# Register loads one at a time, the last sums on TensorE, weight splits behind the table: a post-norm attention and MoE layer

## The diff under test

TensorE loads four expert numbers at first and then one for each tile, in the middle of the W2 product, in place of batches of eight. Of the eight late splits two move ahead of the norm of the first sequence, one follows each of the first three sequences, and three move behind the table, where VectorE makes the low parts; GpSimd makes its low parts in four pieces each. GpSimd builds 32 diagonal matrices (128 x 128, the gate on the diagonal) between the gathers of tiles 3 to 7. At the end TensorE sums identity times x1 and diagonal times expert row in PSUM, for two tiles of tokens at a time, in eight transfers instead of four.

```diff
-LOADS = (0, 4, 12, 20, 28, 36, 44, 47)
+LAST_BANKS = (6, 7, 0, 1, 2, 3, 5, 4)
+DIAGONALS = {3: 8, 4: 6, 5: 6, 6: 6, 7: 6}
+LATE_POOL = 5
+LATE_FETCHES = ((3,), (4, 5), (6,), (7,))
 # SyncE
-                for n in range(W_SLOTS + 2 * b, min(W_SLOTS + 2 * b + 2, E // 2)):
+                for n in LATE_FETCHES[b]:
                     late_fetch(n)
+            for d in range(DUOS):       # read-back in eight, and the stores too
+                sp.dma_start(yg[:, 2 * d:2 * d + 2, :, :]..., y_scr[...]).then_inc(yg_in[d], 16)
 # GpSimd
-                pool.tensor_tensor(low, stage, high, ALU.subtract).then_inc(wch_lo, 1)
+                for c in range(FC):
+                    ins = pool.tensor_tensor(low[:, c, :], stage[:, c, :], high[:, c, :], ALU.subtract)
+                ins.then_inc(wch_lo, 1)
             norm_factor(0)
-            for b in range(B):
-                if b + 1 < B:
-                    norm_factor(b + 1)
-                late_low(2 * b)
-                late_low(2 * b + 1)
+            late_low(0)
+            norm_factor(1)
+            late_low(1)
+            late_low(2)
+            norm_factor(2)
+            late_low(3)
+            norm_factor(3)
+            late_low(4)
             for j in range(MOE_TILES):
                 gather(j)
+                for n in range(made_diagonals, made_diagonals + DIAGONALS.get(j, 0)):
+                    ...
+                    pool.tensor_tensor(diagonal[c][:, t, :], ident[:, :], gate[:, t, c:c + 1].to_broadcast([P, P]),
+                                       ALU.mult).then_inc(diag_rdy, 1)
                 if j >= BEHIND:
                     scatter(j - BEHIND)
-                pool.tensor_tensor(yg[:, b, :, 0, :], yg[:, b, :, 0, :], x1[:, QT * b:QT * (b + 1), :], ALU.add)
 # ScalarE
             attention_copy(1)
+            late_high(0)
+            late_high(1)
             for b in range(B):
                 ...
-                for n in (2 * b, 2 * b + 1):
-                    ...
-                    act.copy(high, stage).then_inc(wch_hi, 1)
+                if b + 1 < B:
+                    late_high(b + 2)
             ...                          # the table's parts
+            for n in range(LATE_POOL, E // 2):
+                late_high(n)
 # VectorE, behind the gates
+            late_low(5)
+            late_low(6)
             tokens(0, 0, False)
             tokens(1, 1, False)
+            late_low(7)
             hidden(0, 0)
             ...
+            for d in range(DUOS):        # statistics straight from PSUM, no sums
+                dve.wait_ge(f_sum, d + 1)
+                for i in range(2):
+                    dve.bn_stats(fst[:, 2 * d + i, :], ps[:, LAST_BANKS[d], i * H:(i + 1) * H]).then_inc(f_step, 1)
 # TensorE
-            pe.wait_ge(wch_lo, A_HALVES + E // 2)
             turn_tokens(0)
             ...
-                if j + 2 == len(e) < MOE_TILES:
-                    experts()
+                if j == 0:
+                    pe.wait_ge(wch_lo, A_HALVES + E // 2)
                 def ahead(n):
                     ...
+                    if n == 4 and len(e) < MOE_TILES:
+                        experts(1)
+            for d in range(DUOS):
+                ...
+                for t, dst in sums(d):
+                    pe.matmul(dst, ident[:, :], x1[:, t, :], start=(t % 2 == 0), stop=False, skip_group_check=True)
+            pe.wait_ge(diag_rdy, TT * TOPK)
+            for d in range(DUOS):
+                pe.wait_ge(yg_in[d], 16)
+                for t, dst in sums(d):
+                    for c in range(TOPK):
+                        ins = pe.matmul(dst, diagonal[c][:, t, :], yg[:, t, c, :], start=False, ...)
+                ins.then_inc(f_sum, 1)
```

More of the change, by code:

```diff
@@ L46 @@
 BEHIND = 7
-LOADS = (0, 4, 12, 20, 28, 36, 44, 47)
+DUOS = TT // 2
+LAST_BANKS = (6, 7, 0, 1, 2, 3, 5, 4)
+DIAGONALS = {3: 8, 4: 6, 5: 6, 6: 6, 7: 6}
+FIRST_EXPERTS = 4
 F32 = mybir.dt.float32
@@ L173, in post_norm_moe_layer @@
         hlo = hw[:, 2048:3072].rearrange("p (r n) -> p r n", r=2)
[L175 to L181, removed]
+        diagonal = [v.rearrange("p (t n) -> p t n", n=P) for v in (hold_v[:, 1024:3072], hold_q[:, 2048:4096])]
+        yg = w1[:, 0:E // 2, :].rearrange("p e c -> p (e c)").bitcast(F32).rearrange("p (t k n) -> p t k n", t=TT, k=TOPK)
+        fin = w2[:, 0:E // 4, :].rearrange("p e c -> p (e c)").bitcast(F32).rearrange("p (t n) -> p t n", t=TT)
+        fst = hold_w[:, 0:96].rearrange("p (t c) -> p t c", t=TT)
+        fmv = hold_w[:, 96:128].rearrange("p (t c) -> p t c", t=TT)
+        fve, fsd, frs, fnb = [hold_w[:, 128 + 16 * n:144 + 16 * n] for n in range(4)]
         st = sb("st", [P, QT, 6], F32)
@@ L255, in post_norm_moe_layer @@
         y_out = [sem("y_out0"), sem("y_out1")]
-        yg_in = [sem(f"yg_in{b}") for b in range(B)]
+        yg_in = [sem(f"yg_in{d}") for d in range(DUOS)]
         f_rec = sem("f_rec")
-        f_scaled, f_sum, f_step, fvar, fstd, fnb_rdy, fin_rdy, fin_out = (
-            sem("f_scaled"), sem("f_sum"), sem("f_step"), sem("fvar"), sem("fstd"), sem("fnb_rdy"), sem("fin_rdy"),
+        diag_rdy, f_sum, f_step, fvar, fstd, fnb_rdy, fin_rdy, fin_out = (
+            sem("diag_rdy"), sem("f_sum"), sem("f_step"), sem("fvar"), sem("fstd"), sem("fnb_rdy"), sem("fin_rdy"),
             sem("fin_out"))
-        yidx_rdy, f_first, fwarm = sem("yidx_rdy"), sem("f_first"), sem("fwarm")
+        yidx_rdy, fwarm = sem("yidx_rdy"), sem("fwarm")
         def w1_views(e, buf):
@@ L401, in _ @@
             sp.wait_ge(y_out[1], 16 * (MOE_TILES // 2))
-            for b in range(B):
[L403 to L410, removed]
+            for d in range(DUOS):
+                sp.dma_start(yg[:, 2 * d:2 * d + 2, :, :].rearrange("p i k n -> p i (k n)"),
+                             y_scr[TOPK * 2 * P * d:TOPK * 2 * P * (d + 1), :].rearrange("(i p k) n -> p i (k n)", p=P, k=TOPK)
+                             ).then_inc(yg_in[d], 16)
+            for d in range(DUOS):
+                sp.wait_ge(fin_rdy, d + 1)
+                sp.dma_start(out[2 * P * d:2 * P * (d + 1), :].rearrange("(i p) n -> p i n", p=P),
+                             fin[:, 2 * d:2 * d + 2, :]).then_inc(fin_out, 16)
+            sp.wait_ge(fin_out, 16 * DUOS)
         @block.gpsimd
@@ L497, in scatter @@
                                         ysb[:, j % 2, :], None).then_inc(y_out[j % 2], 16)
+            made_diagonals = 0
             for j in range(MOE_TILES):
                 gather(j)
+                for n in range(made_diagonals, made_diagonals + DIAGONALS.get(j, 0)):
+                    t, c = n // TOPK, n % TOPK
+                    if n == 0:
+                        pool.wait_ge(gate_step, 3)
+                    pool.tensor_tensor(diagonal[c][:, t, :], ident[:, :], gate[:, t, c:c + 1].to_broadcast([P, P]),
+                                       ALU.mult).then_inc(diag_rdy, 1)
+                made_diagonals += DIAGONALS.get(j, 0)
                 if j >= BEHIND:
@@ L504, in _ @@
                 scatter(j)
[L507 to L510, removed]
         @block.scalar
@@ L580, in attention_copy, with late_high @@
                     act.copy(aT[:, c, :], ps[:, c, :]).then_inc(aT_cp, 1)
+            def late_high(n):
+                act.wait_ge(wch_in[n % W_SLOTS], 16 * (TURNS + n // W_SLOTS + 1))
+                act.wait_ge(pv_done, QT * GROUPS)
+                _, stage, (high, _) = w2_views(E // 2 + n, n % W_SLOTS)
+                act.copy(high, stage).then_inc(wch_hi, 1)
             attention_copy(0)
             attention_copy(1)
+            late_high(0)
+            late_high(1)
             for b in range(B):
@@ L599, in _ @@
                     attention_copy(b + 2)
-                for n in (2 * b, 2 * b + 1):
-                    act.wait_ge(wch_in[n % W_SLOTS], 16 * (TURNS + n // W_SLOTS + 1))
-                    act.wait_ge(pv_done, QT * GROUPS)
-                    _, stage, (high, _) = w2_views(E // 2 + n, n % W_SLOTS)
-                    act.copy(high, stage).then_inc(wch_hi, 1)
+                if b + 1 < B:
+                    late_high(b + 2)
             act.wait_ge(gexp_in, B)
@@ L636, in _, with deviation @@
             result(MOE_TILES - 1, 0, True)
[L638 to L642, removed]
-            act.sqrt(warm[:, :], ones_f[:, 0:1]).then_inc(fwarm, 1)
[L646 to L650, removed]
-            deviation(0)
[L653 to L660, removed]
+            act.sqrt(warm[:, :], ones_f[:, 0:1]).then_inc(fwarm, 1)
+            def deviation(d):
+                act.wait_ge(fvar, d + 1)
+                act.sqrt(fsd[:, 2 * d:2 * d + 2], fve[:, 2 * d:2 * d + 2]).then_inc(fstd, 1)
+            deviation(0)
+            for d in range(DUOS):
+                if d + 1 < DUOS:
+                    deviation(d + 1)
+                act.wait_ge(fnb_rdy, d + 1)
+                for i in range(2):
+                    t = 2 * d + i
```

(51 more changed lines are left out.)

## The program it belongs to

```python
x = L0_attn_hidden_states                                   # (4, 512, 256)
x = _layernorm(x + attention(x, w_qkv, w_o))
logits = x @ router_w                                       # (2048, 16)
top_vals, top_ids = jax.lax.top_k(logits, 2)
probs = jax.nn.softmax(top_vals, axis=-1)
for e in range(16):
    h = jax.nn.silu(x @ W1[e]) @ W2[e]                      # 256 -> 512 -> 256
    out = out + combine[:, e:e + 1] * h                     # combine: probs of the chosen two, else 0
return _layernorm(x + out)
```

## Where the time went without the edit

| what | us |
|---|---|
| time, median of 3 (lowest to highest) | 460.68 (459.82 to 461.5) |
| the profiled execution, its own time | 461.12 |
| its span | 458.2 |
| PE, DVE, ACT, POOL busy in the span | 367.4, 247.3, 228.2, 228.3 |
| store of x1 for the third sequence, on the chain | 243.48, took 5.68 |
| first gather issued | 270.29 |
| read-back of the expert rows issued, first of four landed | 422.96, 428.68 |
| last ScalarE work before the last store, end | 454.8 |

### One profiled run, no edit

How to read it: one execution, slowest core, us unless ns; L and a number is a source line. 1 busy time by engine, 2 the same in 40 slices (tenths; PEclk the granted TensorE clock), 3 DMA queues, 4 the chain that set the end, 5 groups by cost and what they waited for, 6 DMA issues and landing times.

```text
span 458.2 us, 9920 instructions
## 1 busy us (share of the span) xinstructions
PE 367.4 (80%) x3627; PEld 263.0 (57%) x3627; DVE 247.3 (54%) x541; ACT 228.2 (50%) x395; POOL 228.3 (50%) x285
## 2 busy tenths in 40 slices
PE   1997889999999999978886339998989898996000
PEld 0564344454545454535776229898989898995000
DVE  3542946677877787721696663333333333331593
ACT  5443046787777777783777132332333233333245
POOL 3000035757676667672467335665656565643140
PEclk9999558999999999999995557999999999999555
DMA  8989603655546535226256102232222232321905
GB/s 275 321 279 272 188 6 94 167 141 156 140 118 186 159 96 151 86 92 182 92 186 183 47 25 79 83 90 84 94 82 93 82 94 74 93 74 51 353 20 177
DMA packets 46530, 60.33 MB, mean 132 GB/s; under 512 B 5082, under 2 KB 36058, under 8 KB 46490
## 3 DMA queue, kind: packets, MB, share of 16 engines
q1 hardware_dynamic: 41978, 47.44, 34.3%
q0 software_dynamic: 4512, 12.33, 8.9%
HBM read 40.78 MB, written 18.74 MB: 130 GB/s over the span
## 4 chain that ended last, share of the span: by engine, by line
PE 66%; DVE 16%; DMA 7%; ACT 4%; issue 3%; SPq 1%; POOL 1%; ACTq 0%
PE ps L1126 14%; PE ps L1139 13%; PE ps L983 9%; PE ps L948 8%; PE ps L969 8%; PE ps L904 5%; DVE m L694 5%; PE ps L951 3%; PE ps L1114 2%; DVE w L883 2%; PE ps L992 2%; DMA hold_q<-maskb 1%; DMA w<-y_scr 1%; DMA x_scr<-hold_q 1%; PE ps L1081 1%
## 5 line engine op out<-in xcount | busy, mean ns | idle before, releaser
L694 DVE TENSOR_REDUCE m<-ps 128x1 f32<-128x512 f32 (+3 forms) x176 | 102.8, 634 | 42.2 <-PE ps L951 42.1
L557 ACT ACTIVATE w<-ps 128x1024 f32<-128x1024 f32 (+1 forms) x64 | 58.4, 915 | 34.9 <-PE ps L969 34.9
L446 POOL TENSOR_SCALAR_AFFINE_SELECT w<-w 128x256 f32<-128x256 f32 x64 | 26.0, 406 | 99.4 <-ACT w L557 99.3
L1139 PE MATMUL ps<-w,wqkv 128*128 x564 | 69.3, 273 | 6.6 <-issue 6.5
L1126 PE MATMUL ps<-hold_q,w 128*128 128x128 bf16 x1128 | 72.9, 223 | 0.0
L849 DVE TENSOR_TENSOR wqkv<-wqkv 128x512 bf16<-128x512 f32 x47 | 32.6, 694 | 74.3 <-ACT wqkv L618 74.3
L488 POOL DMA_INDIRECT hold_v<-x_scr,gidx x47 | 45.6, 971 | 50.1 <-PE ps L1114 34.7
L948 PE MATMUL ps<-w,hold_q 66*128 66x512 bf16 (+3 forms) x256 | 65.1, 324 | 6.4 <-DMA hold_q<-maskb 2.9
L1126 PEld LDWEIGHTS ps<-hold_q,w 128*128 x1128 | 67.2, 100 | 0.0
L1139 PEld LDWEIGHTS ps<-w,wqkv 128*128 128x128 bf16 x564 | 52.9, 98 | 13.3 <-issue 7.4
L618 ACT ACTIVATE wqkv<-ps 128x512 f32<-128x512 f32 x47 | 28.1, 597 | 62.7 <-PE ps L1126 62.7
(11 more groups left out here) (133 smaller groups left out, 474.7 us busy)
## 6 DMA issues: line engine op xcount, KB each, us to landing
hold_w<-W_dram SPq DMA_DIRECT2D x32, 512.0 KB, 4.8
q_scr<-w SPq DMA_DIRECT2D x16, 256.0 KB, 2.6
k_scr<-w SPq DMA_DIRECT2D x16, 256.0 KB, 3.2
hold_q<-q_scr SPq DMA_DIRECT2D x16, 256.0 KB, 3.7
w<-k_scr SPq DMA_DIRECT2D x16, 256.0 KB, 4.5
w<-y_scr SPq DMA_DIRECT2D x4, 1024.0 KB, 9.0
ax<-xT_dram SPq DMA_DIRECT2D x4, 512.0 KB, 7.5
x_scr<-hold_q SPq DMA_DIRECT2D x4, 512.0 KB, 4.2
```

The lines of the kernel that those rows point to most:

```text
L557: act.activation(dst, src, ACT.Exp, scale=1.0 / HD ** 0.5).then_inc(exp_done, 1)
L694: dve.tensor_reduce(m8[:, g % 2, heads[0]:heads[-1] + 1, i], bank, X, ALU.max).then_inc(bank_free, 1)
L1139: ins = pe.matmul(ps[:, 4 + k, 0:H], h[:, k, c * P:(c + 1) * P], blocks[c, r], start=(n == 0), stop=(n == len(terms) - 1))
```

## Expected

TensorE was taken to set the expert loop's pace, at full clock, 2.87 us a tile. Loads, splits, end and diagonals summed as 460.7 - 7.5 - 4 - 9 + 6.5, about 447 us, between 438 and 455.

## Timing with the edit

Faster: a run takes 2.5% less time than it did.

| | kernel before | changed kernel |
|---|---|---|
| time, median (lowest to highest), 4 runs each | 460.25 (459.64 to 461.5) us | 448.88 (448.36 to 449.02) us |
| ratio of the times, with its 95% interval | | 0.9747 (0.9724 to 0.9771) |
| the profiled execution: its own time, its span | 461.12, 458.2 us | 448.36, 446.6 us |
| PE, DVE, ACT, POOL busy in the span | 367.4, 247.3, 228.2, 228.3 us | 389.4, 236.1, 224.2, 231.7 us |

The change makes the kernel 11.4 us faster; 447 us had been forecast. Four points of each trace cut the span into stretches that show where the time went: the first product of the output projection, the issue of the first gather, the end of the last W2 product, and the end.

A forecast was written before the change was run, and what follows sets the result against it.

The forecast's parts named there:

- Loads: Expert loop: batches of eight register loads cost TensorE about 1.3 us plus 0.16 each; single loads should hide, 7.5 us less.
- Splits: Before the table: pieces and three splits fewer take about 2.5 us off, third x1 store meets fewer fetches; 4 us in all.
- Diagonals: Expert loop: 32 diagonals, 14 us ahead of the first scatter, stall tile 4's W2 product about 6 us; 6.5 taken.
- the clock: Expert loop: perhaps some tiles at the lower clock with the stall of about 6 us, together taken as 6.5.
- End: From the read-back: 35.2 us become about 26 with the sums on TensorE, so 9 us less.
- the strongest way to a slower kernel: TensorE's clock falls to half in the final sums, which then take 30 us; with halved loop tiles too, about 465.
- Its other half: Same slower case, expert loop: the stall also halves the clock for several tiles; about 465 with the slow final sums.

## Looking back

### Why the prediction was right, and which of its terms were not

The forecast was 447 us, between 438 and 455, from a sum of four terms; 448.88 was measured. The main cause of the 11.4 us gained is that TensorE loads its expert numbers one at a time, 7.3 us; the moved weight splits made the stretch up to the first gather 3.6 shorter. The new end, with the sums on TensorE, is 10.3 us shorter, but the 32 diagonal matrices that it needs took 9.2 of it back in the expert loop, so that the two nearly cancel: with the old end put back and the diagonals left out, the kernel took 449.96 us. Attention took 0.4 us more, which makes the 11.6 us between the two traces. The number came closer than its terms: the loss by the diagonals was taken 2.7 us too small, the gain at the end 1.3 us too small, and part of one error made up for the other.

**Loads: right.** The prediction read from the kernel before that five batches of eight registers each cost TensorE 1.3 us of issue and 0.16 in the next product, while a batch of three cost at most 0.1, so that the price goes by registers and single loads hide: 7.5 us. With the old end and no diagonals the loop was 7.3 us shorter than before. With the batches back the kernel took 453.96 us, 5.1 more and not 7.5, since the first batch fell into a wait that was there anyway and the lower clock behind that wait happened to last 1.0 us less. By the two batch sizes I estimate a register at (1.47 - 0.09) / 5 = 0.28 us. Single loads also stand in a new place, in the middle of a product, and no run has single loads in the old place or batches in the new. The Trainium skill, "Runtime: NRT & Kernel Launch", section "Instruction fetch mechanics", has about 200 ns a register even in bulk, for loads from HBM. These come from on-chip memory: the trace agrees that the price goes by the register, and has 0.28 us.

**Splits: the size right, the reason in part wrong.** 4 us were forecast: 2.5 of them from cutting GpSimd's long subtractions into pieces, which hold VectorE up less, and from three splits fewer, and the rest from a shorter wait for the third sequence's store of x1. 3.6 came, but the pieces gave hardly any of it. With GpSimd's low parts whole, the new order kept and the diagonals spread over the loop, the stretch up to the first gather was only 0.25 us longer than with pieces, although a four-column subtraction took 1.6 us again in place of 0.17. The hold-ups in the first sequence's routing were real, but next to them TensorE's output projection takes nearly as long, so that taking them away uncovers it. The gain came from the order. ScalarE began the fourth sequence's norm 1.3 us sooner, and the wait for the third store, 1.9 us, went away as forecast: it landed in 3.2 us in place of 5.7. The copy behind both began 32.1 us behind the output projection in place of 35.3. The Trainium skill, "SBUF — State Buffer", section "SBUF: two separate sides", says that a VectorE instruction with two SBUF inputs and a GpSimd instruction that reads SBUF lock each other out for a whole instruction; the traces agree, with 1.6 us behind a piece of 1024 columns and 0.17 to 0.50 behind pieces of 256.

**Diagonals: the mechanism right, the size short.** The prediction said that 32 diagonals ahead of the first scatter make the W2 product of tile 4 wait some 6 us, and took 6.5 with the clock. The wait was 6.3 us, and the clock was the term that was mis-sized: behind the wait TensorE worked for 5.7 us at a granted clock of about 0.5, which cost 2.9 and not 0.5, 9.2 in all. Within the wait errors cancelled. The scatter was issued 24.0 us behind the first gather, not 24.6, and the product could have begun at 21.8, not 21.4; but from the scatter's landing to the product it took 1.7 us that the sum did not have, since ScalarE makes tile 4's Silu behind the copy that waits for the scatter, and VectorE the low part behind the Silu. A diagonal had been taken at 0.45 us; most took 0.36 from one to the next, and the slow ones beside VectorE's work bring the 32 to 13.7 us, 0.43 each. With one diagonal a tile behind the gathers of tiles 8 to 39, and nothing else changed, the kernel took 439.07 us.

**A term that was not in the sum.** The splits moved behind the table run on VectorE just as GpSimd hurries through the diagonals: one diagonal took 1.48 us beside a split. With the old splits back the first gather came 3.2 us later, but GpSimd reached the first scatter 1.4 us sooner behind it, and the kernel took 449.03 us, no more than with the new ones. The clock rose 0.9 us sooner and the end was 1.1 us shorter, neither of which is shown to be of the splits. With the diagonals out of the way, the same edit cost some 3 us (442.13 against 439.07). So beside the early diagonals the moved splits brought nothing to the kernel's time, and 1.4 us of that loss are explained.

**End: right, a little small.** 35.2 us from the read-back were to become 26 (first transfer 4.3, sums 14.9, statistics and scaling 3.3, store 3.4); they became 25.0 (3.9, 15.1 with one wait for a transfer, 3.4, 2.6). Of what the old end cost, some 4.3 us were four VectorE sums that took 5.84 us beside GpSimd's additions, where the same four took 1.58 without them. The identity products kept TensorE busy up to the first transfer, and the granted clock was 1.00 until the last sum, so the strongest way to a slower kernel, sums at half the clock, did not come about. Its other half, tiles at half the clock behind the wait in the loop, did.

### What to carry to other kernels

Helper work on an idle engine is placed by what that engine owes next: 13.7 us of diagonals cost 9.2 where they stood ahead of the first scatter and 0.2 in the loop where one went into each tile's slack. What an engine saves ahead of its wait for another one is spent in that wait (the first batch of loads, 1.5 us), and work moved to run beside the engine waited for makes the wait longer (1.4 us); so such a wait is to be taken away first and the other gains measured afterwards. Price a wait on TensorE at its length plus the work that runs at the lower clock behind it.

### What the runs showed of the hardware

After 6.2 us of idle TensorE, with the clock at 1.00 up to then, the next tile's work ran at the lower level and cost 2.9 us more; in two other kernels it cost 1.9 us behind 5.4 us of idle and 2.0 behind 6.3. So what the clock costs behind such a wait varies by a microsecond, one trace each, and not with its length. Loads of three registers stayed within the slack of the loop but for 0.09 us; loads of eight showed 1.47 us of the roughly 2.2 that the estimate of 0.28 a register gives.
